# z transposed by DMA instead of on TensorE, in a macaron of feed-forward and attention phases

## The diff under test

From the fourth phase on (`PET = 3`) a tile of z is transposed by one DMA on SP's queue, out of `ztm` right into `zfm`; TensorE's transposes and ScalarE's copies stay for phases 0 to 2 only. SP issues the transposes between the stores of finished rows and the loads of new ones; two semaphores, for even and odd tiles, tell of their landing. During feed-forward phases the normalisations of tiles 2 and 3 come after relu 1 and relu 4; for the phase behind an attention phase all four normalisations stand between the tanh operations of attention's v and r stage. `zfm` gets 16 columns ahead of each block; the last of them holds the token before, the first ones keep it from block to block. The reciprocal of the denominator moves out of `ztm` into the fourth quarter of an X slot, so the gates have three places there and not four. The identity moves into the start of the buffer of `wot`, whose weights are loaded once the last transpose on TensorE is done.

```diff
 WNAMES = ["fwkt", "fwrt", "fwvt", "wkt", "wvt", "wrt", "wot"]
 MNAMES = ["mukt", "murt", "mxkt", "mxvt", "mxrt"]
 RING = 6
+LEAD = 16
+PET = 3
 
 
 def seq_of(p):
...
 def fill_no(p):
 
     return sum(n_fill(q) for q in range(p))
+def n_early(p):
+    return 2 if p < NPH and not is_attn(p - 1) else 0
 
 
 def vr_fill():
...
-    zfm = [sb(f"zfm{s}", [128, 8 * (BLK + 1)], BF16) for s in range(2)]
+    zfm = [sb(f"zfm{s}", [128, 8 * (LEAD + BLK)], BF16) for s in range(2)]
     z3 = [zfm[s][:].rearrange("p (cc t) -> p cc t", cc=8) for s in range(2)]
...
-    zl_all = sb("zlast", [128, 48], BF16)
-    zlast = [zl_all[:, 8 * k:8 * k + 8] for k in range(6)]
+    idb = w_sb["wot"][:, 0:128]
...
 
     def gate(p, j):
 
-        o = BLK * (j % 4)
+        o = BLK * (j % 3)
         return X[slot_no(p, 0)][:].bitcast(F32)[:, o:o + BLK]
 
-    rden = ztm[0][:].bitcast(F32)
+    def rden_of(p):
+        return X[slot_no(p, 0)][:].bitcast(F32)[:, 3 * BLK:4 * BLK]
 
     def vbank(p, j):
         return bank(fill_no(p) + 8 + VR.index(f"v{j}"))
...
             n = 4 * p + t
             t_.wait_ge(aN, n + 1)
             if n > 0:
-                t_.wait_ge(aZ, n)
+                t_.wait_ge(aEv, n)
             z = ztm[n % 2]
             last = None
             for cc in range(8):
                 last = t_.transpose(Tp[:, cc * 128:(cc + 1) * 128],
-                                    z[:, cc * 128:(cc + 1) * 128], idb[:])
+                                    z[:, cc * 128:(cc + 1) * 128], idb)
             last.then_inc(sT, 1)
 
         def weight_ready(p, name, k):
...
             f0 = fill_no(p)
             for j in range(8):
                 chunk(p, 0, name, j, f0 + j).then_inc(sK, 1)
-                if j % 2 == 1 and 0 < p < NPH - 1:
+                if j % 2 == 1 and 0 < p < PET - 1:
                     transposes(p + 1, j // 2)
 
         def ffn(p):
...
             k = 8 * (mix_no(p) + m) + cc
             v.wait_ge(aM, k + 1)
             x = xslot(p, m)[:, cc, :]
-            v.scalar_tensor_tensor(x, z3[seq_of(p)][:, cc, 0:BLK],
+            v.scalar_tensor_tensor(x, z3[seq_of(p)][:, cc,
+                                                    LEAD - 1:LEAD + BLK - 1],
                                    omu_ap(p, m, cc), x, ALU.mult,
                                    ALU.add).then_inc(vX, 1)
 
...
         s_.drain().then_inc(sDec, 1)
         s_.wait_ge(sPro, 1)
 
+        def tile_transposed(n):
+            if n < 4 * PET:
+                s_.wait_ge(sT, n + 1)
+            else:
+                s_.wait_ge(sTd[n % 2], 16 * ((n - 4 * PET) // 2 + 1))
         def norm(p, t):
             if p >= NPH:
                 return
             n = 4 * p + t
             s_.wait_ge(gR, n + 1)
             if n >= 2:
-                s_.wait_ge(sT, n - 1)
-            if t == 0 and p >= 2 and is_attn(p - 2):
-                s_.wait_ge(gQ, 8 * attn_no(p - 2) + 8)
+                tile_transposed(n - 2)
             s_.activation(ztm[n % 2][:], rtile(p, t), AF.Identity,
                           bias=rn[n % 4][:, 1:2],
                           scale=rn[n % 4][:, 0:1]).then_inc(aN, 1)
 
         def evict_z(p, t):
+            n = 4 * p + t
+            if t == 0 and p >= 2:
+                s_.wait_ge(vX, 8 * mix_no(p - 1))
+                s_.wait_ge(aM, 8 * mix_no(p - 1))
+                s_.wait_ge(aZ, 2 * p - 2)
+            tile_transposed(n)
+            s_.copy(z3[seq_of(p)][:, :,
+                                  LEAD + 128 * t:LEAD + 128 * (t + 1)],
+                    Tp[:].rearrange("p (cc t) -> p cc t",
+                                    cc=8)).then_inc(aEv, 1)
+        def column_before(p):
             if p >= NPH:
                 return
-            n, s = 4 * p + t, seq_of(p)
-            zl = zlast[2 * ((p % 6) // 2) + s].unsqueeze(2)
-            if t == 0:
-                if p >= 2:
-                    s_.wait_ge(vX, 8 * mix_no(p - 1))
-                    s_.wait_ge(aM, 8 * mix_no(p - 1))
-                s_.copy(z3[s][:, :, 0:1], zl)
-            s_.wait_ge(sT, n + 1)
-            s_.copy(z3[s][:, :, 1 + 128 * t:129 + 128 * t],
-                    Tp[:].rearrange("p (cc t) -> p cc t",
-                                    cc=8)).then_inc(aZ, 1)
-            if t == 3:
-                s_.wait_ge(aZ, n + 1)
-                s_.copy(zl, z3[s][:, :, BLK:BLK + 1])
+            z = z3[seq_of(p)]
+            k = (p % 6) // 2
+            if p >= 2:
+                s_.wait_ge(vX, 8 * mix_no(p - 1))
+                s_.wait_ge(aZ, 2 * p - 2)
+            s_.copy(z[:, :, LEAD - 1:LEAD], z[:, :, k:k + 1]).then_inc(aZ, 1)
+        def column_kept(p):
+            z = z3[seq_of(p)]
+            k = (p % 6) // 2
+            if p < PET:
+                s_.wait_ge(aEv, 4 * p + 4)
+            else:
+                tile_transposed(4 * p + 2)
+                tile_transposed(4 * p + 3)
+            s_.wait_ge(aZ, 2 * p + 1)
+            s_.copy(z[:, :, k:k + 1],
+                    z[:, :, LEAD + BLK - 1:LEAD + BLK]).then_inc(aZ, 1)
 
         def mu_z(p, m, cc):
             if p >= NPH:
                 return
             k = mix_no(p) + m
             if cc == 0:
-                s_.wait_ge(aZ, 4 * p + 4)
+                if m == 0:
+                    column_kept(p)
                 if USED[p, m]:
                     s_.wait_ge(*USED[p, m])
             s_.activation(xslot(p, m)[:, cc, :],
-                          z3[seq_of(p)][:, cc, 1:BLK + 1], AF.Identity,
+                          z3[seq_of(p)][:, cc, LEAD:LEAD + BLK], AF.Identity,
                           scale=mu_ap(p, m, cc)).then_inc(aM, 1)
 
-        def after_k(p, j):
+        def after_relu(p, j):
 
             q = p + 1
-            if j == 1:
-                evict_z(q, 0)
+            if q < PET:
+                if j == 1:
+                    evict_z(q, 0)
+                    norm(q, 2)
+                elif j == 3:
+                    evict_z(q, 1)
+                elif j == 5:
+                    evict_z(q, 2)
+                elif j == 6:
+                    norm(q, 3)
+                    column_before(q)
+                elif j == 7:
+                    evict_z(q, 3)
+            elif j == 1:
                 norm(q, 2)
-            elif j == 3:
-                evict_z(q, 1)
-            elif j == 5:
-                evict_z(q, 2)
-            elif j == 6:
+            elif j == 4:
                 norm(q, 3)
             elif j == 7:
-                evict_z(q, 3)
+                column_before(q)
 
         def ffn(p):
             fi, q, nx = ffn_no(p), p + 1, p + 2
...
                 s_.wait_ge(sK, 8 * p + j + 1)
                 s_.activation(ka(j), bank(f0 + j), AF.Relu).then_inc(aK, 1)
                 if p > 0:
-                    after_k(p, j)
+                    after_relu(p, j)
             if p == 0:
+                column_before(1)
                 norm(1, 0)
                 norm(1, 1)
                 evict_z(1, 0)
...
                 if t < 2:
                     for cc in range(4):
                         mu_z(q, 1, 4 * t + cc)
-                else:
+                elif t - 2 < n_early(nx):
                     norm(nx, t - 2)
 
         def attn(p):
             ai, q, nx = attn_no(p), p + 1, p + 2
             f0 = fill_no(p)
+            rden = rden_of(p)
+            mu_z(p, 2, 0)
             for j in range(8):
                 s_.wait_ge(sK, 8 * p + j + 1)
                 if j == 4:
                     s_.wait_ge(vR, 4 * p)
                 s_.activation(ek(j), bank(f0 + j), AF.Exp).then_inc(aK, 1)
-                mu_z(p, 2, j)
-                after_k(p, j)
+                if j < 7:
+                    mu_z(p, 2, j + 1)
             for j in range(8):
                 s_.wait_ge(sAr, 8 * ai + j + 1)
-                if j >= 4:
-                    s_.wait_ge(vG, 8 * ai + j - 3)
+                if j >= 3:
+                    s_.wait_ge(vG, 8 * ai + j - 2)
                 s_.activation(gate(p, j), rbank(p, j), AF.Tanh,
                               scale=0.5).then_inc(aTa, 1)
                 if j == 1:
...
                     s_.wait_ge(aD, 2 * ai + 1)
                     s_.activation(rden, rden, AF.Exp,
                                   scale=-1.0).then_inc(aD, 1)
+                elif j >= 2 and j < 6:
+                    norm(q, j - 2)
+                elif j == 6:
+                    column_before(q)
             for cc in range(8):
                 mu_z(q, 0, cc)
             for cc in range(4):
                 mu_z(q, 1, cc)
-            norm(nx, 0)
-            norm(nx, 1)
+            for t in range(n_early(nx)):
+                norm(nx, t)
             for cc in range(4, 8):
                 mu_z(q, 1, cc)
 
+        column_before(0)
         norm(0, 0)
         norm(0, 1)
         evict_z(0, 0)
...
         weight("fwvt", 0, 8)
         for t in range(4):
             rstd(1, t)
-        for nm in WNAMES[3:]:
+        for nm in WNAMES[3:6]:
```

(57 more changed lines are left out.)

## What the kernel has to compute

```python
def ffn(z):                      # z = layernorm(x); z_prev = z shifted by one token
    r = sigmoid((mu_r*z + (1-mu_r)*z_prev) @ W_r.T)
    k = (mu_k*z + (1-mu_k)*z_prev) @ W_k.T
    return r * (square(relu(k)) @ W_v.T)

def attn(z):
    k = (z*mix_k + z_prev*(1-mix_k)) @ Wk.T     # v with mix_v, r (a sigmoid) with mix_r
    # per head, over the tokens: num = sa + exp(u+k)*v, den = sb + sum(exp(u+k))
    # sa = ew*sa + exp(k)*v;  sb = ew*sb + sum(exp(k))
    return (r * num/den) @ Wo.T

x = x + 0.5*ffn(layernorm(x))
x = x + attn(layernorm(x))
x = x + 0.5*ffn(layernorm(x))
```

## The kernel as it stood

| quantity | value |
| --- | --- |
| time, median of 3 runs | 1284.21 us (1282.6 to 1363.63) |
| profiled execution, its own time | 1285.62 us |
| its span, slowest of 8 cores | 1284.1 us (cores 1279.5 to 1284.1) |
| granted TensorE clock | 0.980 to 0.984 |
| TensorE busy, matmuls and transposes | 1190.4 us (93%), 5904 instructions |
| VectorE busy | 946.4 us (74%) |
| ScalarE busy | 724.8 us (56%) |
| GpSimd busy | 321.5 us (25%) |
| chain that ended last | TensorE 66%, VectorE 14%, issue 10%, ScalarE 8% |
| transposes on TensorE (L278) | 768, in 96 tiles |
| copies Tp to zfm on ScalarE (L590) | 96, 97.5 us busy, 1016 ns each |
| normalisations on ScalarE (L575) | 96, 118.7 us busy, 1237 ns each |
| DMA | 49.60 MB, mean 39 GB/s; idle in most of the span between blocks |

### Profiler output for the unedited kernel

The page is one execution under the profiler, slowest core; times in us unless marked ns, Lnnn a source line. Parts: engine busy times, 40 slices in busy tenths (PEclk is TensorE's granted clock), DMA queues, the critical chain, the costliest instruction groups (busy, mean ns, idle before and its releaser), DMA issues.

```text
span 1284.1 us, 19535 instructions; the slowest of 8 cores (1279.5 to 1284.1 us)
## 1 busy us (share of the span) xinstructions
PE 1190.4 (93%) x5904; PEld 552.6 (43%) x5904; DVE 946.4 (74%) x1507; ACT 724.8 (56%) x1044; POOL 321.5 (25%) x476
## 2 busy tenths in 40 slices
PE   2899998989999998989999999898999999989898
PEld 1444443444444443434444444343444444444443
DVE  3567897976765889896667678988766767989743
ACT  5656637374576645546645764645566566373731
POOL 5610342511011152430011016161101103425100
PEclk9999998999999999999999999899999999999999
DMA  9993000003200000001230000000222000000011
GB/s 189 184 165 57 1 1 1 1 5 128 99 34 1 1 1 1 1 1 58 75 132 1 1 1 1 1 1 1 105 77 82 1 1 1 1 1 2 1 66 66
DMA packets 17812, 49.60 MB, mean 39 GB/s; under 512 B 2224, under 2 KB 2352, under 8 KB 17712
## 3 DMA queue, kind: packets, MB, share of 16 engines
q1 hardware_dynamic: 9648, 33.68, 7.5%
q0 software_dynamic: 8064, 14.68, 7.5%
HBM read 46.26 MB, written 16.78 MB: 49 GB/s over the span
## 4 chain that ended last, share of the span: by engine, by line
PE 66%; DVE 14%; issue 10%; ACT 8%; POOL 1%; DMA 0%; DVEq 0%; ACTq 0%; SPq 0%; POOLq 0%
PE G L296 27%; PE G L309 17%; PE G L311 17%; DVE S L520 4%; PE Tp L278 4%; DVE G L526 3%; DVE X L425 3%; ACT ztm L575 2%; ACT X L605 2%; ACT zfm L590 2%; ACT E L629 1%; DVE R L533 1%; DVE small L525 1%; DVE small L413 1%; DVE small L414 1%
## 5 line engine op out<-in xcount | busy, mean ns | idle before, releaser
L425 DVE SCALAR_TENSOR_TENSOR X<-zfm,small,X 128x512 bf16<-128x512 bf16 x448 | 318.0, 746 | 50.8 <-ACT X L605 50.4
L605 ACT ACTIVATE X<-zfm,sml_s 128x512 bf16<-128x512 bf16 x448 | 287.3, 710 | 22.4 <-PE G L296 22.4
L296 PE MATMUL G<-X,fwkt_s 128*128 128x512 bf16 x1024 | 240.4, 388 | 4.8 <-DVE X L425 4.2
L575 ACT ACTIVATE ztm<-R,small 128x1024 bf16<-128x1024 f32 x96 | 118.7, 1237 | 152.6 <-POOL small L728 152.6
L309 PE MATMUL G<-fwvt_s,E 128*128 128x512 bf16 x512 | 195.2, 381 | 0.0
L311 PE MATMUL G<-fwvt_s,E 128*128 128x512 bf16 x512 | 195.0, 381 | 0.0
L311 PE MATMUL G<-fwrt_s,X 128*128 128x512 bf16 x512 | 194.7, 380 | 0.0
L309 PE MATMUL G<-fwrt_s,X 128*128 128x512 bf16 x512 | 194.7, 380 | 0.0
L722 POOL TENSOR_SCALAR small<-small 128x1 f32<-128x1 f32 x96 | 24.3, 253 | 680.4 <-DVE small L416 674.5
L296 PEld LDWEIGHTS G<-X,fwkt_s 128*128 128x128 bf16 x1024 | 100.2, 100 | 123.9 <-issue 19.6
L450 DVE SCALAR_TENSOR_TENSOR E<-E,G 128x1024 f32<-128x1024 f32 x64 | 78.1, 1220 | 99.8 <-PE G L311 99.8
(11 more groups left out here) (59 smaller groups left out, 1416.0 us busy)
## 6 DMA issues: line engine op xcount, KB each, us to landing
R<-x SPq DMA_DIRECT2D x32, 512.0 KB, 3.5
out<-R SPq DMA_DIRECT2D x32, 512.0 KB, 2.7
fwkt_s<-fwkt POOLq DMA_DIRECT2D x8, 256.0 KB, 9.9
fwrt_s<-fwrt POOLq DMA_DIRECT2D x8, 256.0 KB, 18.9
fwvt_s<-fwvt POOLq DMA_DIRECT2D x8, 256.0 KB, 28.5
wkt_s<-wkt POOLq DMA_DIRECT2D x8, 256.0 KB, 17.8
wvt_s<-wvt POOLq DMA_DIRECT2D x8, 256.0 KB, 27.4
wrt_s<-wrt POOLq DMA_DIRECT2D x8, 256.0 KB, 35.7
```

The lines of the kernel that those rows point to most:

```text
L296: last = t_.matmul(bank(f), w3[name][:, j, 128 * cc:128 * (cc + 1)], x[:, cc, :], start=cc == 0, stop=cc == 7)
L425: v.scalar_tensor_tensor(x, z3[seq_of(p)][:, cc, 0:BLK], omu_ap(p, m, cc), x, ALU.mult, ALU.add).then_inc(vX, 1)
L575: s_.activation(ztm[n % 2][:], rtile(p, t), AF.Identity, bias=rn[n % 4][:, 1:2], scale=rn[n % 4][:, 0:1]).then_inc(aN, 1)
L605: s_.activation(xslot(p, m)[:, cc, :], z3[seq_of(p)][:, cc, 1:BLK + 1], AF.Identity, scale=mu_ap(p, m, cc)).then_inc(aM, 1)
```

## On the chip

The edit saved 2.8% of the run time.

The changed kernel takes 1247.38 us (median; 1246.11 to 1248.53), the kernel before 1283.93 us: a ratio of 0.9715, 95% interval 0.9693 to 0.9737, so 2.9% faster. The profiled execution of the changed kernel took 1248.53 us, its span is 1247.0 us.

A forecast was written before the change was run, and what follows sets the result against it. The prediction took TensorE, working in program order and held up by transposes in the k stages, to bound the kernel. Savings of 38 + 45 + 25 = 108 us, less 10 us, gave 1284 - 98 = about 1186 us, range 1155 to 1265.

The forecast's parts named there:

- the gross gain: On the TensorE path that sets the end: 38 + 45 + 25 = 108 us saved, before 10 us set against it.
- Transposes on TensorE: 84 of 96 tiles leave TensorE; each tile's eight transposes delay the next matmul by 0.45 us: 38 us saved.
- its waits for them: TensorE's waits for the PSUM tile's copy out and for normalisations: of 52 us remaining, some 45 us go.
- slow stretches behind the waits: Matmuls behind a wait are slow since ScalarE empties banks late; fewer copies give perhaps 1.5 us in most phases, 25 us.
- a transposing DMA is fast enough: Up to some 7 us, a feed-forward phase's last tile lands near the end of the k stage, where z is first wanted.
- the way to a slower kernel: Transposes of 12 us or more overrun the k stage; about 7 us in each of 20 phases, about 1325 us.
- the term of 10 us for what comes back: Set against the 108 us, for gates with three places and for VectorE in r and v stages: 10 us.
- gates that wait with three places: Gates wait with three places; charged within a joint 10 us, no size of its own.
- VectorE as the next limit: VectorE, nearly full in r and v stages, becomes the next limit; charged within the same joint 10 us.
- its 1107 us: TensorE's time for 5136 real matmuls, from sixteen in 3.62 us without waits; the other 177 us are transposes, waits and ends.

## Looking back

### Why the prediction was right in direction and wrong in size

The kernel got 37 us faster (1283.9 to 1247.4 us); the forecast was 98 us (1186 us, range 1155 to 1265). The measured time lies in the range, but the saving is little more than a third of the one forecast.

Right: the gross gain. Transposes on TensorE, its waits for them and slow stretches behind the waits, all in the k stages, were put at 38 + 45 + 25 = 108 us; the k stages of phases 2 to 22 got 94 us shorter, and the waits alone fell from 67.7 to 24.3 us. Right too: a transposing DMA is fast enough. It lands in 3.1 us, where the way to a slower kernel needed 12.

Wrong: the term of 10 us for what comes back, set for gates that wait with three places and for VectorE as the next limit. It was 59 us in r and v stages (less 2.5 in output stages). The main cause is VectorE's queue of work between two attention phases, 33.6 of the 59 us; the second is the chain of stores and loads, about 21 us. Both stood right behind the transposes, in stages that the prediction did not look into. The other 4.2 us lie in the first attentions, where r now waits for a mix (0.86 us in phase 8).

- From the first attention of a pair to the second, VectorE works without a pause: residuals, statistics, then the mixes that r waits for. Before the change TensorE spent much of the same time in the k stage, in a wait that the profile names after the transposes' copy and at a lower clock behind it. In phase 9, a second attention, k and r and v took 23.9 + 28.5 = 52.4 us before and 14.9 + 36.9 = 51.7 us after: nine microseconds came off the k stage and eight returned one stage later. In four such places r and v became 33.6 us longer. With VectorE's statistics cut to an eighth of their columns there, the median over the cores went down by 12 to 19 us in the changed kernel, and by 14 us in the kernel before as well. With the mixes for r cut to an eighth too (and the loads of rows left out), r and v of the second attention were as short as those of the first, 29.1 to 29.5 us, with the transposes by DMA and the three gate places as they were.
- The prediction did name VectorE as the next limit, but as nearly full in r and v in general; it did not add up VectorE's queue at the one place where two attentions meet. Work that keeps VectorE busy for 22 us from the start of k to the last mix (486.0 to 508.4 us after the change) stood against 13.8 us of matmuls. The trace of before already had it: there the same queue ran from the start of k at 498.8 us to 524.0 us, with 2.45 us idle in four places, so some 22.7 us of work. Its end:

```profile
522.64 0.69 DVE L480 TENSOR_TENSOR S<-S,E 128x512 f32<-128x512 f32 x1 [0.87 <-ACT E L665]
523.25 0.75 DVE L425 SCALAR_TENSOR_TENSOR X<-zfm,small,X 128x512 bf16<-128x512 bf16 x1
```

- The second loss, about 21 us of r and v in the phases at and behind the storing ones (5, 6, 11, 12, 17, 18), and 3.7 us in one k stage: rows of the next block are stored, loaded, measured and normalised in a fixed chain. With k stages 3 us shorter there is less time for it, and on SP the transposes, each waiting for a normalisation, stood ahead of the third and fourth store. With the stores put ahead of the transposes the kernel took 1236.1 to 1236.7 us, some 10 us less; with the loads left out 1227.6 to 1228.0 us, 19 us less.
- A wrong reading underneath: the prediction put 25 us on banks that ScalarE empties late, since 16 matmuls behind a wait took 5.71 us and not 3.62. The window of that stretch (its second line), in the kernel before, shows the granted clock at 0.60 of full speed, after the wait of 4.07 us (3.62 / 0.60 is 6.0 us, so the clock alone accounts for the 5.71):

```profile
506.80:510.90 4.10, 0.04 (x1) 0.07 (x2) 4.10 (x8) 4.10 (x9) 1.96 (x3) 0.78 0.00 0
510.90:517.20 6.30, 6.30 (x24) 2.83 (x25) 6.08 (x11) 5.26 (x8) 0.00 (x0) 0.60 0.00 0
```

So that time belongs to waits, and came back with the new ones: after the change the clock was at 0.55 behind the wait for the mixes.

- The gates with three places, which the prediction charged, cost TensorE nothing that can be told: ScalarE waits 71.3 us for them, but the r and v stages with VectorE's backlog cut away are 29.1 to 29.5 us, against 28.5 before the change, and TensorE's wait in them is still one for a mix (0.74 us in phase 9).
- One working of the prediction does not come out as written: 5136 matmuls at 0.22 us are 1130 us, and its 1107 us go by 0.216 us from start to start. Nothing in the forecast rests on it.

With statistics, loads and the mixes for r cut, the kernel took 1194.8 us, close to the 1186 us forecast with 10 us for both losses; since that kernel does less work, this is no proof of the forecast's other terms. Left open: how the other half of the load chain's price divides between slow stores and the order of VectorE's statistics. The second stores of phases 5, 11 and 17 leave 0.4 to 1.1 us behind a load, and the load that waits for each follows 4.2 to 5.9 us later; before the change that took 2.7 to 2.8 us.

### What to carry to other kernels

Before a wait is counted as a gain, follow the engine that would be the next one from its own last idle moment up to the operation that TensorE needs next, stage by stage; where it has next to no idle time, the wait only moves. A releaser (what the profile says ended a wait) is the last link only: ask what held that link. A DMA that waits for compute should not stand in an in-order queue ahead of stores and loads that other stages depend on.

### What the runs showed of the hardware

One transposing DMA of 128 x 1024 bf16 from SBUF to SBUF landed in 3.1 us (median of 84), with 1.22 us in SP's issue against 0.34 us for a plain transfer, and it moved in 1056 packets (88,704 more on its queue for 84 transposes). The Trainium skill, "VectorE: DVE Perf Modes", section "The three transpose paths", gives 1309 ns for one 128 x 128 block by DMA; eight blocks by that figure would be, as an estimate, 10.5 us one by one. The 3.1 us measured for eight in one DMA decide here.

TensorE's clock: behind the wait in phase 12 matmuls of 512 columns start 0.43 us apart (656.82, 657.25), those at full clock 0.216 us apart (16 take 3.62 us in the earlier trace rows). The granted clock there is 0.70 over 11.0 us, with part of it at the lower level of 1.2 GHz and part at 2.4 GHz. The Trainium skill, "TensorE: Matmul & The Clock Gate", section "Wait — 56ns, not 53.3ns?", gives 426.7 and 215.7 ns for these; the trace agrees. Before the change the waits for normalisations and copies (67.7 us, 52 without the one at the start) cost TensorE more than the transposes' own 0.45 us a tile, 38 us for the 84 tiles moved.
